# Making the one-hots of five counting sorts lane by lane, with the digit as a scalar per partition

## The chip, the cores and the metric

The kernel runs on one core of one Trainium2 chip. The metric is device time in microseconds (us) of a whole execution, as the median of several runs. Times inside the kernel come from one profiled execution, counted from the start of its span. The engines are TensorE (PE; PEld is its weight load), VectorE (DVE), ScalarE (ACT), GpSimd (POOL) and SyncE (SP); a trailing q marks an engine's own queue.

## The reference, cut to what matters

The program is a small network on graphs: a typed attention over the 50,000 edges of 3125 nodes, a mixture of experts with an attention over edges, a gated recurrent network with six steps of message passing over the same edges, and another mixture of experts whose router is an attention over 32,768 edges and loops. The core of what the change touches is the sum over the edges of each node:

```python
def _segment_sum(src, seg, n):
    return jax.ops.segment_sum(src, seg, n)
...
x_flat = x.reshape(M, Dc)
h = (x_flat @ W_gat).reshape(M, HEADS, NUM_EXPERTS)
...
e_max = jax.ops.segment_max(e, dst, num_segments=M)
ee = jnp.exp(e - e_max[dst])
denom = jax.ops.segment_sum(ee, dst, num_segments=M)
```

The reference needs no order of the edges. The kernel sorts them, so that the edges of a node lie together: each edge is packed into a 32-bit word, and the words are put in order by two passes of a counting sort, a low digit and a high digit of the destination.

## The kernel before, in words

`rank_words` (L182 to L443) ranks the words of one list by one digit and leaves in `place_at` where each word goes. `scatter_words` (copies at L482 and L483, indirect DMAs at L486) or its looped form (L520, L521 and L524) then has POOL write the words there: a group takes 4 columns of words, with two copies (of the places and of the words) and four indirect DMAs.

The words lie in 128 partitions by `chunks` columns, and the columns are cut into 8 lanes. A turn takes one column of 4 lanes (`width` 4, two `streams` in turn), so a list with 392 columns has 98 turns and one with 288 has 72. In each turn VectorE makes a one-hot `hot` of 4 lanes times `digits` values in bf16 (`one_hot`, L292 to L294): a tensor_tensor compares the lane's digit, broadcast along the values, with the row of counts `count` (0, 1, 2, ...), broadcast over the lanes. There are two loops over the turns:

- The histogram: TensorE adds the one-hots of all words with a matrix of ones (L400) and VectorE turns the counts into a start for each lane and digit (L309 to L336).
- The rank pass: VectorE makes the same one-hots again, TensorE adds a marked one-hot to the running starts (L420), VectorE's `find` takes the maximum of each lane (a tensor_reduce, L349), which is the place of the lane's word, and TensorE takes the mark off and adds the lane's counts. `finish` (L357 to L360) unpacks the places of some columns and lets POOL scatter them.

`hot` has 4 buffers, so a loop has 4 turns; the first 4 are written out and the others are a hardware loop (`stepped`, L93 to L105) with the column in a register. With `keep` all one-hots stay in memory, all turns are written out, and the rank pass makes none. With `room` the last `stay` turns of the histogram are written out (L302 to L305), their one-hots stay in `kept`, and the rank pass makes only the others.

There are five rankings, each in a stage of its own between two barriers of all engines:

- B, about 13 to 185 us: `hgt_rank0`, 128 digits, 98 turns, `keep`.
- C, 185 to 411 us: `cell_rank`, 126 digits, 98 turns, with a rank pass of 98 more one-hots. POOL scatters the words of B beside it. Behind the rank pass TensorE turns weights of the gated network (L2515), which ScalarE copies (L2544).
- F, 709.5 to 1013 us: `hgt_rank1`, 201 digits (so 804 elements a one-hot), 98 turns of which 32 stay; the rank pass makes 66. POOL scatters the cell's words (`cell_sorted`) and then this ranking's.
- G, 1013 to 1101 us: `gat_rank0`, 64 digits, 72 turns, and 72 in the rank pass.
- H, 3813 to 3935 us: `gat_rank1`, 51 digits, 72 turns, and 72 in the rank pass; behind it on VectorE a layer norm of the nodes (L805 to L821).

In each engine's part the order of the work is the order in the code; semaphores tie the engines: `hot_ready` counts the one-hots, `hist_done` and `rank_moved` free the buffers, `rank_ready` and `reduced` pass the rank pass's banks back and forth.

Elsewhere, `sum_cells` (L2384 and L2386) also makes one-hots, each with one tensor_scalar whose scalar is a pointer to a column.

Of the kernel before, what the change touches and what calls it, by code (L numbers as in the profile page):

```python
# [17 lines left out]
BF16 = mybir.dt.bfloat16  # L18
# [3 lines left out]
ALU = mybir.AluOpType  # L22
# [3 lines left out]
P = 128  # L26
# [66 lines left out]
def stepped(eng, n, per, step):  # L93

    for b in range(per):
        step(b, b, 0, True)
    whole = n // per
    if whole > 1:
        with eng.Fori(1, whole, 1) as i:
            for b in range(per):  # L100
                step(i * per + b, b, i, False)
    for b in range(n - whole * per):
        step(whole * per + b, b, whole, False)
# [78 lines left out]
def rank_words(g, tag, words, place_at, words_in, out_dram, chunks, out_chunks, digits, digit_ops, per_tile, align=7,  # L182
# [10 lines left out]
    streams, width = 2, 4  # L193
    lanes = streams * width
    runs = chunks // lanes
    turns = streams * runs
    hots = turns if keep else 4
    size = width * digits
    stay = room.shape[1] * room.shape[2] * 2 // size // hots * hots if room is not None else 0
# [15 lines left out]
    def sb(name, shape, dt=F32):  # L215
        return ctx.enter_context(nc.sbuf_tensor(f"{tag}_{name}", shape, dt))

    t0 = place_at
    t1 = sb("t1", [P, chunks], I32)
    digit = sb("digit", [P, chunks], BF16)  # L220
    hot = sb("hot", [P, hots, width, digits], BF16)
    place = t1[:, :].bitcast(F32)
    total = sb("total", [P, digits])
# [16 lines left out]
    hot_ready = g.sem(f"{tag}_hot_ready")  # L240
# [11 lines left out]

    by_lane = digit[:, :].rearrange("p (q j) -> p q j", q=lanes)
    place_lane = place[:, :].rearrange("p (q j) -> p q j", q=lanes)
    count = g.count_bf[:, 0:digits].unsqueeze(1).to_broadcast([P, width, digits])

    def lanes_of(b):
        return slice(b % streams * width, (b % streams + 1) * width)

    def column(i, b):  # L260
        return bass.ds(i * (hots // streams) + (b // streams + lead), 1)

    def bank_of(b, k):
        return rank[:, b % streams * banks + k, 0:side * digits]

    def hot_of(b, k):
        return hot[:, b % hots, k * side:(k + 1) * side, :].rearrange("p l d -> p (l d)")

    def staying(t, k=0, n=width):
        at = t * size + k * side * digits  # L270
        return room[:, :, :].rearrange("p c d -> p (c d)").bitcast(BF16)[:, at:at + n * digits]

    block = g.block
    @block.sync
    def _(sp):
        sp.dma_start(words[:, :], words_in).then_inc(loaded, 16)
        sp.wait_ge(filled, 1)
        sp.dma_start(out_dram.rearrange("(p c) o -> p (c o)", p=P), fill[:, :]).then_inc(padded, 16)
        sp.wait_ge(padded, 16)

    @block.vector
    def _(dve):
# [7 lines left out]
        ch.step(dve.tensor_copy(digit[:, :], t0[:, :]))  # L290

        def one_hot(i, b):  # L292
            dve.tensor_tensor(hot[:, b % hots, :, :], by_lane[:, lanes_of(b), column(i, b)].to_broadcast(
                [P, width, digits]), count, ALU.is_equal).then_inc(hot_ready, 1)  # L294

        def hist_step(t, b, i, first):
            if not first:
                dve.wait_ge(hist_done, t + (1 - hots))
            one_hot(i, b)

        stepped(dve, turns - stay, hots, hist_step)
        for t in range(stay):  # L302
            dve.tensor_tensor(staying(t).rearrange("p (l d) -> p l d", l=width),
                              by_lane[:, lanes_of(t), t // streams:t // streams + 1].to_broadcast([P, width, digits]),
                              count, ALU.is_equal).then_inc(hot_ready, 1)  # L305

        dve.wait_ge(hist_done, turns)
        for b in range(streams * banks):
# [29 lines left out]
        def rank_step(t, b, i, first):  # L338
            if not first:
                dve.wait_ge(rank_moved, t + (stay + 1 - hots))  # L340
            if not keep:
                one_hot(i, b)
            if stay or not (first and b < streams):
                find(t + (stay - streams), b, column(i, b - streams))

        def find(t, b, at_column):
            gate(dve, g, rank_ready, t + 1)
            at = b % streams * banks
            dve.tensor_reduce(place_lane[:, lanes_of(b), at_column].rearrange("p (k l) o -> p k (l o)", k=banks),  # L349
                              by_bank[:, at:at + banks, :, :], AX, ALU.max).then_inc(reduced, 1)  # L350
# [44 lines left out]
    @block.tensor  # L395
    def _(pe):
        def hist_step(t, b, i, first):
            pe.wait_ge(hot_ready, t + 1)
            for k in range(banks):
                mm = pe.matmul(bank_of(b, k), g.ones_bf[:, :], hot_of(b, k), start=first and b < streams, stop=True,  # L400
                               skip_group_check=True)
            mm.then_inc(hist_done, 1)

        stepped(pe, turns - stay, hots, hist_step)
        for t in range(stay):
            pe.wait_ge(hot_ready, turns - stay + t + 1)
            for k in range(banks):
                mm = pe.matmul(bank_of(t, k), g.ones_bf[:, :], staying(t, k, side), start=False, stop=True,
                               skip_group_check=True)
            mm.then_inc(hist_done, 1)  # L410
        pe.wait_ge(start_ready, 1)
        for b in range(streams):
            for k in range(banks):
                q = b * width + k * side
                pe.matmul(bank_of(b, k), g.ones[0:1, 0:P], start[0:1, q:q + side, :].rearrange("p l d -> p (l d)"),
                          start=True, stop=True)

        def weigh(b, by, stays=None):
            for k in range(banks):
                mm = pe.matmul(bank_of(b, k), by[:, :], hot_of(b, k) if stays is None else staying(stays, k, side),  # L420
                               start=False, stop=True, skip_group_check=True)
            return mm

        def rank_step(t, b, i, first):
            if first and b < streams and stay:
                move(stay - streams + b, b, stay - streams + b)
            elif not (first and b < streams):
                move(t + (stay - streams), b - streams)
            if not keep:
                pe.wait_ge(hot_ready, t + (turns + 1))  # L430
            weigh(b, mark).then_inc(rank_ready, 1)

        def move(t, b, stays=None):
            pe.wait_ge(reduced, t + 1)
            weigh(b, g.from_bf, stays)
            weigh(b, unmark, stays).then_inc(rank_moved, 1)

        for t in range(stay):
            if t >= streams:
                move(t - streams, t, t - streams)  # L440
            weigh(t, mark, t).then_inc(rank_ready, 1)
        stepped(pe, turns - stay, hots, rank_step)


# [112 lines left out]
def rank_edges(g, e, n, room=None, plan=None):  # L557

    digits, digit_ops, per_tile = sort_plan(g, e)[n]
    words_in = e.once.rearrange("(p c) o -> p (c o)", p=P) if n else e.packed[:, :]  # L560
    rank_words(g, f"{e.tag}_rank{n}", e.words, e.place, words_in, e.sorted if n else e.once, e.raw_chunks,
               e.room if n else e.raw_chunks, digits, digit_ops, per_tile, 7,
               e.typed and n == 0, room, plan)
# [1719 lines left out]
def rank_cells(g, e, packed):  # L2283

    def digit(ch, words, t0, t1):
        ch.step(ch.eng.tensor_scalar(t0[:, :], words[:, :], 7, 31, ALU.logical_shift_right, ALU.bitwise_and))
        cell_group(ch, t1, t0)
        ch.step(ch.eng.tensor_scalar(t0[:, :], words[:, :], NODE_BITS + 7, 31, ALU.logical_shift_right,
                                     ALU.bitwise_and))
        ch.step(ch.eng.scalar_tensor_tensor(out=t0[:, :], in0=t0[:, :], scalar=float(e.per_dst), in1=t1[:, :],  # L2290
                                            op0=ALU.mult, op1=ALU.add))
        ch.step(ch.eng.tensor_scalar(t0[:, :], t0[:, :], float(e.bins), None, ALU.min))

    rank_words(g, "cell_rank", e.words, e.place, packed[:, :], e.sorted, e.raw_chunks, e.room, e.bins + 1, digit, 1,
               8)
# [1343 lines left out]
```

## Time and profile before

| what | us |
|---|---|
| median of 3 runs | 7193.88 |
| lowest and highest | 7185.98, 7194.1 |
| the profiled execution's own time | 7178.99 |
| its span, first to last instruction | 7177.3 |
| VectorE busy in the span | 3444.1 (48%) |
| POOL busy in the span | 3307.4 (46%) |
| VectorE busy in C (226.0 us) | 189.1 |
| VectorE, POOL busy in F (303.8 us) | 256.4, 243.7 |
| VectorE, POOL busy in G (87.8 us) | 80.8, 64.0 |
| VectorE busy in H (121.5 us) | 100.6 |

The shares are means over stages with different limits. The profile is of one execution, whose own time is that of the third row; the runs of the first row are others.

### The profile page before, as it was taken

How to read it: one execution, taken by the hardware profiler on the slowest of the kernel's cores; microseconds unless marked ns; L12 is line 12 of the kernel's file. 1: busy time of each engine (PE TensorE's matmuls, PEld its weight loads, DVE VectorE, ACT ScalarE, POOL GpSimd, SP SyncE). 2: the span in 40 equal slices, each digit the busy share in tenths (PEclk: the TensorE clock that was granted, in tenths of full speed). 3: DMA queues.
4: the chain of work that ended last, by engine and by line, in shares of the span. 5: the costliest groups of instructions: out<-in, count | busy, mean ns of one | idle time of the engine just before them, and what ended most of it. 6: DMA issues, size and time to landing. Idle time of an engine off the chain costs nothing. (4 is left out here: it accounts for less than half of the span.)

```text
span 7177.3 us, 89121 instructions
## 1 busy us (share of the span) xinstructions
PE 5478.0 (76%) x24263; PEld 3280.4 (46%) x24271; DVE 3444.1 (48%) x8768; ACT 1815.0 (25%) x3395; POOL 3307.4 (46%) x3954
## 2 busy tenths in 40 slices
PE   7658757967737784992665899999999999766365
PEld 1124223433323333882222566666666665644254
DVE  7842983257787752113998433333333322344312
ACT  0011001112214411220786223223222323122111
POOL 3777877767777765766700533700000000077112
PEclk9779889988959996996996999999999999755587
DMA  3023002334413413672103522222222221100055
GB/s 111 16 57 96 1 2 80 94 111 131 131 37 102 119 29 107 190 198 75 20 1 136 130 79 92 84 87 83 92 83 88 85 81 64 34 8 8 11 183 166
DMA packets 511129, 592.86 MB, mean 83 GB/s; under 512 B 179281, under 2 KB 429852, under 8 KB 510844
## 3 DMA queue, kind: packets, MB, share of 16 engines
q1 hardware_dynamic: 394428, 445.71, 19.7%
q0 software_dynamic: 116416, 143.55, 8.3%
q8 instruction: 155, 2.54, 0.1%
q14 instruction: 130, 1.06, 0.1%
HBM read 398.49 MB, written 187.14 MB: 82 GB/s over the span
## 5 line engine op out<-in xcount | busy, mean ns | idle before, releaser
L2818 PE MATMUL gg_p_all<-gg_edges,gg_tail 128*128 128x384 bf16 (+2 forms) x2700 | 841.4, 312 | 0.0
L3026 DVE SCALAR_TENSOR_TENSOR gg_gates<-gg_into,gg_per_edge,gg_p_all 128x384 f32<-128x384 uint16 (+2 forms) x216 | 124.0, 576 | 1084.2 <-PE gg_p_all L2846 1084.2
L2818 PE MATMUL gg_p_all<-gg_edges,nodes 128*128 128x384 bf16 (+2 forms) x2700 | 602.8, 313 | 33.3 <-DMA gg_much_rows<-row_table,gg_who 28.4
L2818 PE MATMUL gg_p_all<-gg_edges,gg_main 128*128 128x384 bf16 (+2 forms) x2700 | 600.2, 312 | 25.4 <-DMA gg_much_rows<-row_table,gg_who 25.4
L3216 POOL DMA_INDIRECT gs_from_rows<-src_table,gat_src_row x312 | 295.0, 946 | 484.4 <-SPq L133 389.6
L2890 ACT CAST gg_edges<-gg_packed 128x3200 bf16<-128x3200 uint16 x150 | 427.9, 2853 | 219.9 <-DMA gg_packed<-cell_counts 219.9
L486 POOL DMA_INDIRECT hgt_once<-hgt_scatter_what,hgt_scatter_at x392 | 409.6, 1045 | 117.6 <-issue 88.0
L2441 PE MATMUL ce_p_cell<-ce_hot_at,e_picks 128*128 128x512 f16 (+1 forms) x1280 | 247.3, 320 | 280.3 <-DVE ce_hot_at L2386 212.8
L1182 POOL DMA_INDIRECT hs_keys<-kv_table,hgt_key_row x416 | 394.4, 948 | 144.9 <-issue 78.6
L486 POOL DMA_INDIRECT hgt_sorted<-hgt_scatter_what,hgt_scatter_at x392 | 397.5, 1014 | 117.4 <-issue 85.7
L3092 POOL DMA_INDIRECT gg_main<-row_table,gg_who x3 | 2.9, 954 | 928.7 <-DMA row_table<-gg_tail 928.7
L2846 PE MATMUL gg_p_all<-gg_message,gg_w 128*128 128x384 f32 (+2 forms) x1296 | 396.9, 456 | 16.6 <-ACT gg_message L2898 16.6
L2837 PE MATMUL gg_p_all<-state,gg_w 128*128 128x384 f32 (+2 forms) x1296 | 396.2, 456 | 1.1 <-DVE gg_move L3033 1.1
L1597 PE MATMUL ha_p_sum<-ha_weighted,ha_hot 128*128 128x258 f32 x832 | 293.1, 458 | 124.6 <-DVE ha_weighted L1543 103.7
L2906 ACT ACTIVATE gg_gates<-gg_gates,gg_b_both 128x384 f32<-128x384 f32 (+2 forms) x216 | 125.6, 584 | 998.9 <-DVE gg_gates L3026 998.9
L1123 PE MATMUL hq_p_rows<-q,hq_hot_t 128*128 x832 | 329.2, 484 | 37.6 <-issue 26.8
L1502 POOL DMA_INDIRECT ha_values<-kv_table,hgt_src_row x314 | 309.3, 985 | 102.0 <-issue 64.9
L2818 PEld LDWEIGHTS gg_p_all<-gg_edges,nodes 128*128 128x128 bf16 x2700 | 262.6, 98 | 187.7 <-DMA gg_much_rows<-row_table,gg_who 29.5
L524 POOL DMA_INDIRECT gat_once<-gat_scatter_what,gat_scatter_at x288 | 288.7, 1002 | 125.1 <-issue 64.3
L2818 PEld LDWEIGHTS gg_p_all<-gg_edges,gg_main 128*128 128x128 bf16 x2700 | 261.8, 98 | 178.0 <-DMA gg_much_rows<-row_table,gg_who 26.6
L2148 PE MATMUL e_p_hid<-e_xe,e_w 128*128 128x256 f32 x1472 | 332.1, 383 | 1.7 <-DMA e_b<-in_L_ffn_b_dram 0.8
L2818 PEld LDWEIGHTS gg_p_all<-gg_edges,gg_tail 128*128 128x128 bf16 x2700 | 265.5, 98 | 141.8 <-issue 4.2
(597 smaller groups left out, 11456.6 us busy)
## 6 DMA issues: line engine op xcount, KB each, us to landing
gg_packed<-cell_counts SPq DMA_DIRECT2D x150, 800.0 KB, 4.4
e_w<-in_L_ffn_W_dram SPq DMA_DIRECT2D x64, 1024.0 KB
kv_table<-hp_kr SPq DMA_DIRECT2D x50, 1024.0 KB
e_w<-in_L_ffn_W_dram SPq DMA_DIRECT2D x56, 512.0 KB
cell_counts<-cell_acc SPq DMA_DIRECT2D x5, 4000.0 KB
row_table<-nodes SPq DMA_DIRECT2D x42, 384.0 KB
row_table<-gg_tail SPq DMA_DIRECT2D x84, 192.0 KB
row_table<-gg_main SPq DMA_DIRECT2D x42, 384.0 KB
```

What stands on the lines that cost most here:

```text
L486: pool.indirect_dma_start(out=out_dram, out_offset=bass.IndirectOffsetOnAxis(ap=at[:, b:b + 1], axis=0), in_=what[:, b:b + 1], in_offset=N ...
L524: pool.indirect_dma_start(out=out_dram, out_offset=bass.IndirectOffsetOnAxis(ap=at[:, b:b + 1], axis=0), in_=what[:, b:b + 1], in_offset=N ...
L1123: pe.matmul(p_rows[:, k % 2:k % 2 + 1, 0:width], hot_t[:, k % deep, :], values[:, bass.ds(tile, 1), :], start=True, stop=True).then_inc(fo ...
L1182: pool.indirect_dma_start(out=keys[:, at:at + 2, :].rearrange("p k d -> p (k d)") if both else keys[:, at, :], out_offset=None, in_=kv_tab ...
L1502: pool.indirect_dma_start(out=values[:, b, :], out_offset=None, in_=by_value, in_offset=bass.IndirectOffsetOnAxis(ap=e.src_row[:, c:c + 1] ...
L1597: pe.matmul(p_sum[:, b, 0:wide], hot[:, b, :], weighted[:, b, :], start=True, stop=True).then_inc(summed, 1)
L2148: mm = pe.matmul(p_hid[:, (c * pairs + m // 2) % 4, m % 2, :], w1_sb[:, k, h, m * P:(m + 1) * P], xe[:, c % 2, h, :], start=h == 0, stop=h ...
L2818: pe.matmul(p_all[:, half, 0:n], part_of(step, t, part)[:, half * P:(half + 1) * P], edges[:, turn % 2, t, 0:n], start=t == 0 and part == ...
L2837: pe.matmul(p_all[:, bank, 0:n], w[:, h, col + k * P:col + (k + 1) * P], state[:, h, own], start=h == 0, stop=bank == NH and h == halves - 1)
L2846: mm = pe.matmul(p_all[:, bank, 0:n], w[:, h, col + k * P:col + (k + 1) * P], message[:, h, 0:n], start=bank == NX and h == 0, stop=h == h ...
L2890: act.copy(edges[:, turn % 2, :, j * P:(j + 1) * P], packed[:, n % deep, :, :]).then_inc(s["spread"], 1)
L3216: pool.indirect_dma_start(out=from_rows[:, c % SLOTS, :], out_offset=None, in_=src_table, in_offset=bass.IndirectOffsetOnAxis(ap=e.src_row ...
```

## The change

In all five rankings a turn's one-hot is made by four tensor_scalars, one for each lane: each compares the row of counts, no longer broadcast, with the lane's digit, read as a scalar per partition. The digits are kept in f32 instead of bf16. Each of the four adds one to `hot_ready`, and TensorE waits for four times the count.

```diff
-    digit = sb("digit", [P, chunks], BF16)
+    digit = sb("digit", [P, chunks])
...
-    count = g.count_bf[:, 0:digits].unsqueeze(1).to_broadcast([P, width, digits])
+    count = g.count_bf[:, 0:digits]
...
+    def make_hots(dve, to, b, at_column):
+
+        for k in range(width):
+            q = b % streams * width + k
+            dve.tensor_scalar(to[:, k, :], count, by_lane[:, q, at_column], None, ALU.is_equal).then_inc(hot_ready, 1)
...
         def one_hot(i, b):
-            dve.tensor_tensor(hot[:, b % hots, :, :], by_lane[:, lanes_of(b), column(i, b)].to_broadcast(
-                [P, width, digits]), count, ALU.is_equal).then_inc(hot_ready, 1)
+            make_hots(dve, hot[:, b % hots, :, :], b, column(i, b))
...
         for t in range(stay):
-            dve.tensor_tensor(staying(t).rearrange("p (l d) -> p l d", l=width),
-                              by_lane[:, lanes_of(t), t // streams:t // streams + 1].to_broadcast([P, width, digits]),
-                              count, ALU.is_equal).then_inc(hot_ready, 1)
+            make_hots(dve, staying(t).rearrange("p (l d) -> p l d", l=width), t, slice(t // streams, t // streams + 1))
...
-            pe.wait_ge(hot_ready, t + 1)
+            pe.wait_ge(hot_ready, t * width + width)
...
-            pe.wait_ge(hot_ready, turns - stay + t + 1)
+            pe.wait_ge(hot_ready, (turns - stay + t + 1) * width)
...
-                pe.wait_ge(hot_ready, t + (turns + 1))
+                pe.wait_ge(hot_ready, t * width + (turns + 1) * width)
```

## Rows read from the trace of the kernel before

**Rows 1.** The page's head: the span.
```profile
span 7177.3 us, 89121 instructions
```
**Rows 2.** Timeline, last work of stages B, C, F, G, H: start, duration, [idle before <-releaser].
```profile
178.10 0.27 DVE L774 MEMSET nodes<- 128x256 f32 x1 [0.23 <-DVE hgt_place L360]
...
386.26 1.08 ACT L2544 COPY gw_w<-gw_p_turn 128x512 f32<-128x512 f32 x2 [189.27 <-PE gw_p_turn L2515]
...
410.76 0.19 POOL L482 COPY hgt_scatter_at<-hgt_place 128x8 uint16<-128x8 uint16 x1 [11.40 <-SPq L133]
...
709.52 0.19 POOL L482 COPY cell_scatter_at<-cell_place 128x8 uint16<-128x8 uint16 x1 [17.26 <-POOLq L138]
...
987.05 0.24 DVE L360 SCALAR_TENSOR_TENSOR hgt_place<-hgt_rank_t,hgt_place 128x80 int32<-128x80 int32 x1
...
1013.25 0.19 POOL L482 COPY hgt_scatter_at<-hgt_place 128x8 uint16<-128x8 uint16 x1 [8.16 <-ACTq L133]
...
1099.20 0.46 DVE L360 SCALAR_TENSOR_TENSOR gat_place<-gat_rank_t,gat_place 128x288 int32<-128x288 int32 x1
...
1101.12 0.19 POOL L482 COPY hgt_scatter_at<-hgt_place 128x8 uint16<-128x8 uint16 x1 [7.13 <-POOLq L138]
...
3898.52 12.21 DVE L805 BATCH_NORM_STATS2 ln_stats<-nodes  x25 [0.44 <-DVE gat_place L360]
```
**Rows 3.** Timeline of VectorE, the histograms of B, F, G and H.
```profile
16.73 59.09 DVE L293 TENSOR_TENSOR hgt_rank_hot<-hgt_rank_digit,count_bf 128x512 bf16<-128x512 bf16 x98
...
773.24 29.10 DVE L303 TENSOR_TENSOR kept<-hgt_rank_digit,count_bf 128x804 bf16<-128x804 bf16 x32
...
1016.03 24.25 DVE L293 TENSOR_TENSOR gat_rank_hot<-gat_rank_digit,count_bf 128x256 bf16<-128x256 bf16 x72
...
3819.20 20.78 DVE L293 TENSOR_TENSOR gat_rank_hot<-gat_rank_digit,count_bf 128x204 bf16<-128x204 bf16 x64 [0.17 <-PE gat_rank_rank L400]
```
**Rows 4.** Timeline of VectorE in the cell sums (durations run on into the next instruction).
```profile
3600.03 0.26 DVE L2384 TENSOR_SCALAR e_picks<-cell_place,cell_src_lo 128x128 f16<-128x128 f16 x1
3600.19 0.39 DVE L2386 TENSOR_SCALAR ce_hot_at<-cell_place,cell_at 128x640 f16<-128x640 f16 x1
3600.49 0.49 DVE L2404 TENSOR_TENSOR cell_acc<-cell_acc,ce_part 128x640 uint16 x1
```
**Rows 5.** Timeline of VectorE: a loop of one instruction; two instructions inside a loop.
```profile
3912.88 12.45 DVE L821 TENSOR_SCALAR nodes<-nodes,ln_mean,ln_rstd  x25 [0.34 <-DVE ln_rstd L819]
...
6354.27 0.20 DVE L3236 TENSOR_SCALAR edge_feats<-gs_from_rows 128x64 f32 x1
6354.42 0.20 DVE L3239 SCALAR_TENSOR_TENSOR att<-gs_both 128x16 f32 x1
```
**Rows 6.** Timeline of POOL: first copies of neighbouring scatter groups, at three places.
```profile
805.69 0.20 POOL L482 COPY cell_scatter_at<-cell_place 128x8 uint16<-128x8 uint16 x1
...
811.06 0.20 POOL L482 COPY cell_scatter_at<-cell_place 128x8 uint16<-128x8 uint16 x1
...
3067.20 0.20 POOL L520 COPY gat_scatter_at<-gat_place 128x8 uint16<-128x8 uint16 x1
...
3073.07 0.21 POOL L520 COPY gat_scatter_at<-gat_place 128x8 uint16 x1
...
3480.20 0.20 POOL L520 COPY gat_scatter_at<-gat_place 128x8 uint16 x1
...
3486.47 0.33 POOL L520 COPY gat_scatter_at<-gat_place 128x8 uint16 x1
```
**Rows 7.** Timeline of VectorE: the same one-hot in neighbouring loops, G and H.
```profile
1085.72 0.43 DVE L293 TENSOR_TENSOR gat_rank_hot<-gat_rank_digit,count_bf 128x256 bf16<-128x256 bf16 x1
...
1088.55 0.43 DVE L293 TENSOR_TENSOR gat_rank_hot<-gat_rank_digit,count_bf 128x256 bf16<-128x256 bf16 x1
...
3881.84 0.37 DVE L293 TENSOR_TENSOR gat_rank_hot<-gat_rank_digit,count_bf 128x204 bf16<-128x204 bf16 x1 [0.17 <-PE gat_rank_rank L420]
...
3884.65 0.37 DVE L293 TENSOR_TENSOR gat_rank_hot<-gat_rank_digit,count_bf 128x204 bf16<-128x204 bf16 x1 [0.17 <-PE gat_rank_rank L420]
```

## The prediction

> **What bounds the kernel now.** I read the page first for the span [rows 1], then VectorE's timeline through the five rankings, and then the timeline of all engines at the end of each stage, because a stage is closed by a barrier and only its last engine counts. I call the stages B (hgt ranking 0), C (cell ranking), F (hgt ranking 1), G (gat ranking 0) and H (gat ranking 1, then a layer norm).
>
> At the stage ends the reader is to see who was last [rows 2]. In B it is VectorE: a memset follows its ranking 0.23 us later, and the load behind that closes the stage. In C ScalarE sat idle for 189.27 us, until TensorE had done the ranking's last matmul and turned the weights; POOL has been done for 11.40 us when the next stage starts. In F POOL ends last: VectorE is done at 987.29, POOL's last work ends 8.16 us ahead of the next stage's first copy at 1013.25, that is at 1005.09, so VectorE has 17.8 us to spare. In G VectorE ends last, at 1099.66, POOL 7.13 us ahead of 1101.12, at 1093.99. In H the layer norm starts 0.44 us behind the ranking on the same engine. So VectorE's chain of one-hots and reduces sets the end of B, C, G and H at once, and F ends with POOL's scatter, which runs beside it.
>
> **What the change does.** One tensor_tensor for four lanes becomes four tensor_scalars, each with a scalar pointer. The matmuls, the reduces and every wait keep their place; TensorE's waits count to four times the value and are released by the fourth instruction, as they are now by the only one. The cast L290 writes f32 instead of bf16: five casts, each beside others of 0.3 to 0.6 us, which I put at nothing (at most 1 us together). No DMA is added or moved. What changes is the price of a turn's one-hot: 438 turns in the five histograms (98 in B, C and F, 72 in G and H) and 308 in the rank passes (98 in C, 66 in F, 72 in G and H; B keeps its one-hots).
>
> **Price of a turn now.** Long runs of back-to-back one-hots, divided by their count [rows 3]: 128 digits 59.09/98 = 0.603 us, 201 digits 29.10/32 = 0.909, 64 digits 24.25/72 = 0.337, 51 digits 20.78/64 = 0.325. The first two differ by 292 elements and 0.306 us: 1.05 ns an element, so a fixed 0.066 us per instruction; 126 digits come to 0.595.
>
> **Price of a turn after.** No ranking uses a tensor_scalar with a pointer, but the cell sums do, f16 in and f16 out [rows 4]. From one start to the next, 128 elements take 3600.19 − 3600.03 = 0.16 us and 640 take 3600.49 − 3600.19 = 0.30. That is 0.27 ns an element and a fixed 0.125 us. The element costs a quarter of today's, the fixed part is paid four times: 4 × 0.16 = 0.64 for 128 and 126 digits, 4 × 0.18 = 0.72 for 201, 4 × 0.143 = 0.57 for 64, 4 × 0.139 = 0.56 for 51. The gain is only in 201 digits; break-even on these prices lies near 140 digits.
>
> **What the sequencer adds.** All but B's turns and 32 of F's stand in loops of four turns with the column in a register. A loop of one small instruction turns in 12.45/25 = 0.50 us, and two small dynamic instructions start 0.15 apart [rows 5]. So I charge 0.15 as the least price of a dynamic tensor_scalar (it lifts G and H to 0.60 a turn) and 0.50 − 0.14 = 0.36 for each turn of a loop, where VectorE has no long instruction to hide it behind. Today these long instructions do hide it: 64 digits run at 0.337 through 17 loop turns. The bounds are 0 and these values; I take them in full, because 16 tensor_scalars of 0.16 leave a sequencer of 0.15 no lead.
>
> **The sum, by stage.**
> - B: 98 × (0.64 − 0.603) = +3.6, all on the path.
> - C: 196 × (0.64 − 0.595) = +8.8, and 23 loop turns × 0.36 = +8.3 in the histogram: +17.1. The mixed loop's reduces cover its loop turns.
> - F: the histogram gains 98 × 0.189 = 18.5 and pays 15 × 0.36 = 5.4; the rank pass gains 66 × 0.189 = 12.5. VectorE ends 25.6 earlier, at 961.7. POOL then must follow. Its group (two copies, four indirect DMAs) takes 5.37 us alone (805.69 to 811.06), and on average (1005.09 − 709.52)/42 = 7.04 beside today's one-hots [rows 2, 6]. Beside the cell sums, where tensor_scalars and 16-bit adds keep VectorE busy, a looped group takes 6.27 (3480.20 to 3486.47) against 5.87 without them (3067.20 to 3073.07) [rows 6]: 0.4 more. So I take 5.37 + 0.38 = 5.75: 42 × 5.75 = 241.5, POOL ends at 951.0, and with its 8.2 us behind the last DMA the stage could end at 959.2. VectorE's 961.7, and 1.5 to the next stage as in G, give 963.2: −50. I take −45, as the two hold each other up at the finishes. Bounds: −54 with POOL last, 0 with POOL as slow as today.
> - G: histogram 72 × 0.60 + 17 × 0.36 = 49.3 against 24.3, +25.0. A loop of the rank pass, four one-hots and four reduces of the same size, takes 1088.55 − 1085.72 = 2.83 [rows 7]; after, 4 × (0.60 + 0.337) + 0.36 = 4.11; +1.28 × 18 = +23. Together +48; POOL's 5.7 us of slack lie on the other side and give nothing.
> - H: histogram 49.3 against 72 × 0.325 = 23.4, +25.9. The mixed loop takes 3884.65 − 3881.84 = 2.81, with two waits of 0.17 for TensorE in it [rows 7], so a reduce costs 2.81/4 − 0.325 − 0.085 = 0.29; after, 4 × (0.60 + 0.29) + 0.36 = 3.92, with the waits covered; +1.11 × 18 = +20. Together +46.
>
> Sum: 3.6 + 17.1 − 45 + 48 + 46 = +70. The profiled execution took 7178.99 us (span 7177.3), so 7249; it lies 14.9 below the median of the runs shown, so 7264 on the median's scale.
>
> **Rivals.**
> - *Engine time alone counts.* Loop turns and dispatch hide behind the queue ahead of VectorE. B +3.6, C +8.8, F −50, G 72 × (0.57 − 0.337) + 18 × 0.80 = +31, H +27: +20, 7215. For it: today's loops show no gap at 64 digits [rows 3]. Against it: the 0.50 of a one-instruction loop [rows 5].
> - *Rows of odd length lose the fast rate.* 201 and 51 bf16 elements put every second lane on a 2-byte boundary; all tensor_scalars of [rows 4] have even rows. At half the rate (0.546 ns) 201 digits cost 0.94 a turn, F gives −14, the sum is +101, 7295. At today's 1.05 ns they cost 1.34, VectorE ends F near 1064 (+52), and 51 digits add 144 × 0.11 = 16: +183, 7377. No row here decides it.
> - *POOL stays as slow as today.* A tensor_scalar might hold it up as much as a tensor_tensor does; then F gives 0: +115, 7309. Against it speaks the 0.4 us beside the cell sums [rows 6].
> - *The fixed cost is small (faster).* If a tensor_scalar paid the 0.066 us that a tensor_tensor shows, and 0.10 to dispatch, four lanes of 128 would take 0.40: B −19.5, C 196 × −0.193 + 8.3 = −29.5, F −54, G +19, H +17: −67, 7127. It decides from a fixed cost of 0.095 down, which is where +70 and −67 balance. For it: the tensor_tensor's own price [rows 3]. Against it: the 0.16 of [rows 4].
>
> To that last rival: [rows 4] show a fixed 0.125 us. The Trainium skill ("VectorE: DVE Perf Modes", section on the TRN2 errata) says that VectorE pays a fixed extra latency with every instruction, so that many small tiles pay it each time, and advises tiles of 512 elements or more; that speaks against this change, and the trace agrees in kind. Its table has 58 cycles at 0.96 GHz for the fixed part, 0.060 us, by which the sum would be about −81 (an estimate from that page).
>
> To the odd rows: the same page, section on mode 2×_1P, asks for 4-byte alignment of packed 16-bit data, by which 201 digits would go as in that rival; no run here has shown an odd row yet.
>
> **How the numbers follow.** The sum as worked out 0.48, with its own range 7235 to 7290 (0.015 us either way on the dispatch of G's and H's 1152 tensor_scalars is 17; F by the two bounds' near halves 15); engine time alone 0.16; odd rows at half rate 0.08, at today's rate 0.07; POOL slow 0.10; small fixed cost 0.11. A measurement of this kernel tells 0.2%, 14 us, from no change. Faster by more has 0.11, the last rival; within it 0.05, the lower end of "engine time alone", whose 7215 lies 21 above; slower 0.84. The range 7200 to 7340 leaves out the faster rival and the odd rows at today's rate, 0.18. The predicted time is 7264.
>
> **What would show it.** Right: tensor_scalars of 128 and 126 digits 0.16 apart and of 201 digits 0.18 in the straight-line part; gaps of about 0.36 at each loop turn of the histograms in C, G and H; C longer by 17, F by −45, G by 48, H by 46; POOL's groups in F under 6 us, and VectorE last there. Wrong: a spacing under 0.10 or over 0.20, loops without gaps, odd lanes slower than even ones, or POOL's groups still near 7 us.

## The result, and the profile after

The changed kernel took 7242.16 us (median of 4 runs, 7239.89 to 7244.22) against 7193.06 for the kernel before (7185.98 to 7194.1, one run more than in the table ahead of the prediction): a ratio of 1.007, interval 1.0053 to 1.0088, some 49 us slower. The forecast was slower, 7264, with the range 7200 to 7340.

The page's head after, which answers to [rows 1]:

```profile
span 7242.4 us, 92973 instructions
```

The profiled execution after took 7244.22 us, the one before 7178.99: 65 apart, more than the medians, as the one before lay 15 under its median. The stages tell where the time went. Timeline of the engines after, the start of each stage and the last work in it, answering to [rows 2]:

```profile
189.70 0.60 DVE L290 MEMSET cell_rank_fill<- 128x656 int32 x1 [7.02 <-PEq L138]
...
431.10 0.19 POOL L485 COPY hgt_scatter_at<-hgt_place 128x8 uint16<-128x8 uint16 x1 [19.31 <-SPq L133]
...
730.33 0.42 DVE L290 MEMSET hgt_rank_fill<- 128x432 int32 x1 [9.66 <-PEq L138]
...
982.60 0.24 DVE L363 SCALAR_TENSOR_TENSOR hgt_place<-hgt_rank_t,hgt_place 128x80 int32<-128x80 int32 x1
...
983.87 0.19 POOL L485 COPY hgt_scatter_at<-hgt_place 128x8 uint16<-128x8 uint16 x1 [22.44 <-POOLq L138]
...
1112.60 0.46 DVE L363 SCALAR_TENSOR_TENSOR gat_place<-gat_rank_t,gat_place 128x288 int32<-128x288 int32 x1
...
1114.92 3.47 DVE L946 MEMSET kept<- 128x4096 f32 x1 [1.86 <-PEq L138]
...
3963.58 12.22 DVE L808 BATCH_NORM_STATS2 ln_stats<-nodes  x25 [0.44 <-DVE gat_place L363]
```

A stage is counted from VectorE's first instruction in it to its first one in the next stage (H to VectorE's copy of `state` behind the layer norm), before and after alike:

| stage | before, us | after, us | change | forecast |
|---|---|---|---|---|
| B | 172.6 | 176.7 | +4.1 | +3.6 |
| C | 225.7 | 241.7 | +16.0 | +17.1 |
| F | 303.7 | 253.7 | −50.0 | −45 |
| G | 88.7 | 130.9 | +42.3 | +48 |
| H | 114.9 | 156.8 | +41.9 | +46 |
| sum | | | +54.3 | +70 |

What the profile after has beyond these 54.3 lies almost all between G and H, where nothing was changed: 2711.4 us before, 2721.7 after, and 2713 to 2725 in the profiles of the experiments. So 54.3 is the change's own, and the medians' 49 agrees with it within their interval (38 to 63 us).

The reader is to see who is last in F now: VectorE's last instruction at 982.60, and POOL idle for 22.44 us when the next stage's first copy comes at 983.87, so POOL ended at 961.4. Before, POOL was last.

VectorE's timeline after, answering to [rows 3], for the histograms of B, C, F (both parts) and H (two of its loops):

```profile
16.94 63.79 DVE L264 TENSOR_SCALAR hgt_rank_hot<-count_bf,hgt_rank_digit 128x128 bf16<-128x128 bf16 x392
...
204.41 69.85 DVE L264 TENSOR_SCALAR cell_rank_hot<-count_bf,cell_rank_digit 128x126 bf16<-128x126 bf16 x392
...
734.06 50.23 DVE L264 TENSOR_SCALAR hgt_rank_hot<-count_bf,hgt_rank_digit 128x201 bf16<-128x201 bf16 x264
784.20 24.38 DVE L264 TENSOR_SCALAR kept<-count_bf,hgt_rank_digit 128x201 bf16<-128x201 bf16 x128
...
3851.61 2.46 DVE L264 TENSOR_SCALAR gat_rank_hot<-count_bf,gat_rank_digit 128x51 bf16<-128x51 bf16 x16 [0.20 <-issue]
3854.28 2.46 DVE L264 TENSOR_SCALAR gat_rank_hot<-count_bf,gat_rank_digit 128x51 bf16<-128x51 bf16 x16 [0.20 <-issue]
```

In B, written out, an instruction takes 63.79/392 = 0.163 us (forecast 0.16), 0.65 a turn against 0.603. In F it is 0.190 on average, 0.76 a turn against 0.909. In H the idle 0.20 us stand at every turn of the loop, with nothing to wait for: the gap that the forecast charged, at 0.36 us.

POOL's scatter groups after, in F's histogram and in its rank pass, answering to [rows 6]:

```profile
741.64 0.20 POOL L485 COPY cell_scatter_at<-cell_place 128x8 uint16<-128x8 uint16 x1
...
747.17 0.20 POOL L485 COPY cell_scatter_at<-cell_place 128x8 uint16<-128x8 uint16 x1
...
890.95 0.21 POOL L485 COPY hgt_scatter_at<-hgt_place 128x8 uint16<-128x8 uint16 x1
...
896.32 0.21 POOL L485 COPY hgt_scatter_at<-hgt_place 128x8 uint16<-128x8 uint16 x1
```

Groups stand 5.53 and 5.37 us apart, next to the 5.37 of POOL alone. They fell in C as well, and there it bought nothing: POOL's 11.40 us of idle time ahead of the next stage [rows 2] became 19.31.

### The profile page after: what moved, and what is told of

It is laid out like the page before. It is cut to its first block and busy times, and to the rows that moved or that the text cites. A ratio compares the mean times of both kernels' runs of the same rounds, so it can differ in the third digit from the quotient of the medians.

```text
span 7242.4 us, 92973 instructions
## 1 busy us (share of the span) xinstructions
PE 5508.1 (76%) x24263; PEld 3296.4 (46%) x24271; DVE 3528.6 (49%) x11006; ACT 1815.7 (25%) x3395; POOL 3212.6 (44%) x3954
## 5 line engine op out<-in xcount | busy, mean ns | idle before, releaser
L489 POOL DMA_INDIRECT hgt_once<-hgt_scatter_what,hgt_scatter_at x392 | 387.9, 989 | 117.8 <-issue 88.2
```

The lines of the kernel that those rows point to most:

```text
L489: pool.indirect_dma_start(out=out_dram, out_offset=bass.IndirectOffsetOnAxis(ap=at[:, b:b + 1], axis=0), in_=what[:, b:b + 1], in_offset=N ...
```

## The experiments

Theory: a tensor_scalar has a fixed price near 0.125 us that is paid four times a turn, so only long lanes gain; loops of short instructions pay for each turn of the loop; and F gains at two ends, VectorE's chain and POOL's scatter, of which the later sets the stage. Rivals: F's gain comes from the stages ahead of it, or from VectorE's time alone; the small lanes are slow by dispatch, not by the engine.

**Only F, and all but F.** Each ranking gets the new or the old form by its name:

```diff
-    digit = sb("digit", [P, chunks])
+    lane_hist, lane_rank = tag == "hgt_rank1", tag == "hgt_rank1"
+    per_hist, per_rank = (width if lane_hist else 1), (width if lane_rank else 1)
...
+        if not lane_wise:
+            dve.tensor_tensor(to, all_lanes[:, lanes_of(b), at_column].to_broadcast([P, width, digits]),
+                              count_all, ALU.is_equal).then_inc(hot_ready, 1)
+            return
```

> Only hgt ranking 1 (stage F, 201 digits) makes its one-hots lane by lane; the other four rankings keep the tensor_tensor. Theory (each stage pays by its own digits: four instructions cost less than one only where the lane is long, and F also frees POOL): F 254 us long as in the changed kernel (303.7 before), B, C, G and H as before (172.6, 225.7, 88.7, 114.9), the time some 50 us under before, about 7143. Rival (F gains because the earlier stages were changed too, as POOL comes to it with less work left): F stays over 290 and the time is within 14 us of before.

Measured: 7138.66 us (5 runs) against 7185.11 (9 runs), a ratio of 0.9933, interval 0.992 to 0.9947: 46 us faster than the kernel before and some 100 faster than the changed one (104 by the medians of two sets of runs, 96 when each is taken against the kernel before of its own set). F is 253.0 us long, the other four within 1 us of before. This is the version to keep.

> All rankings but hgt ranking 1 lane by lane. Theory: F as before (303.7 us), B +4, C +16, G +42, H +42, so +104 us, about 7297. Rival (the stages' losses are bound to F's change): the four stages lose less than 80 together.

Measured: 7291.61 us, a ratio of 1.015 (1.0135 to 1.0166), +106; F 303.7, B +4.5, C +16.1, G +42.3, H +42.3, 105 together. The stages pay each for itself.

**F's two ends.** The lines above with `lane_hist` or `lane_rank` set to False. From here on each kernel ran once, so the argument goes by the stages of its profile, and a kernel's time is that of one execution.

> Only the histogram of hgt ranking 1 lane by lane; its rank pass and all other rankings with tensor_tensor. Theory (F's gain is the later of two ends: VectorE's chain, and POOL's scatter, whose groups cost 9.06 us beside a tensor_tensor of 804 elements and 5.5 beside tensor_scalars): VectorE ends 14 earlier, POOL's groups fall to 5.5 in the histogram and stay at 7.2 in the rank pass, POOL ends at about 971, F 270 us long, 34 less. Rival (F gains only VectorE's own time): F 14 less, 289.

> Only the rank pass of hgt ranking 1 lane by lane (66 turns); its histogram and all other rankings with tensor_tensor. Theory (two ends): VectorE ends 10.5 earlier, POOL's groups stay at 9.06 in the histogram and fall to 5.45 in the rank pass, POOL ends at about 974, F 272 us long, 31 less; with the other half alone 34 less, so the two halves together would give 65 where the change gave 50. Rival (VectorE's own time): F 10.5 less, 293.

POOL's timeline with the histogram alone lane by lane: two groups in the histogram, two in the rank pass, and the next stage's first copy:

```profile
756.13 0.20 POOL L497 COPY cell_scatter_at<-cell_place 128x8 uint16<-128x8 uint16 x1
...
761.66 0.20 POOL L497 COPY cell_scatter_at<-cell_place 128x8 uint16<-128x8 uint16 x1
...
938.53 1.01 POOL L497 COPY hgt_scatter_at<-hgt_place 128x8 uint16<-128x8 uint16 x1
...
945.77 1.02 POOL L497 COPY hgt_scatter_at<-hgt_place 128x8 uint16<-128x8 uint16 x1
...
981.81 0.19 POOL L497 COPY hgt_scatter_at<-hgt_place 128x8 uint16<-128x8 uint16 x1 [8.15 <-POOLq L138]
```

and with the rank pass alone:

```profile
761.43 1.03 POOL L497 COPY cell_scatter_at<-cell_place 128x8 uint16<-128x8 uint16 x1
...
770.51 1.02 POOL L497 COPY cell_scatter_at<-cell_place 128x8 uint16<-128x8 uint16 x1
...
915.35 0.20 POOL L497 COPY hgt_scatter_at<-hgt_place 128x8 uint16<-128x8 uint16 x1
...
920.73 0.20 POOL L497 COPY hgt_scatter_at<-hgt_place 128x8 uint16<-128x8 uint16 x1
...
983.02 0.19 POOL L497 COPY hgt_scatter_at<-hgt_place 128x8 uint16<-128x8 uint16 x1 [8.16 <-POOLq L138]
```

Groups go from 5.53 to 7.24 us in the one and from 9.08 to 5.38 in the other, exactly where the form changes, and a POOL copy from 0.20 to 1.02. F measured 270.1 and 273.0 us, as expected 270 and 272: 34 and 31 less. Together they would be 64; the change gave 50, as then POOL ends 21 us ahead and VectorE's chain closes the stage. The rival (VectorE's own time alone) is out by 19 and 20 us. The kernels took 7148.24 and 7146.49 us, against 7185.11 before.

**The loop turns.** VectorE's histograms written out, in the changed kernel:

```diff
-        stepped(dve, turns - stay, hots, hist_step)
+        for t in range(turns - stay):
+            hist_step(t, t % hots, t // hots, t < hots)
```

> The changed kernel with VectorE's histogram turns written out in all rankings instead of the loop of four turns (the rank passes stay loops). Theory (inside the loops the instructions are already at engine speed, and only the turn of the loop costs, some 0.2 us each): the histograms fall to their straight spacing, C 392 x 0.163 = 63.9 us (69.9 in the changed kernel), F 392 x 0.183 = 71.7 (74.5), G 288 x 0.146 = 42.0 (46.5), H 288 x 0.142 = 40.9 (46.4): 18 us less together. Rival 1 (the prediction's dispatch of 0.15 sets the pace of the small ones): G and H stay at 43.2 or more and are equal. Rival 2 (waiting for TensorE's buffers costs it): no change.

VectorE's timeline, the histograms of C, G and H:

```profile
205.27 64.09 DVE L264 TENSOR_SCALAR cell_rank_hot<-count_bf,cell_rank_digit 128x126 bf16<-128x126 bf16 x392
...
981.30 43.38 DVE L264 TENSOR_SCALAR gat_rank_hot<-count_bf,gat_rank_digit 128x64 bf16<-128x64 bf16 x288
...
3830.59 41.09 DVE L264 TENSOR_SCALAR gat_rank_hot<-count_bf,gat_rank_digit 128x51 bf16<-128x51 bf16 x288
```

C fell from 69.9 to 64.1, G from 46.5 to 43.4, H from 46.4 to 41.1. F stayed at 74.5, a miss of the expectation: with 0.18 us an instruction its loop turns were hidden. What lies over 392 × 0.182 there is VectorE's own loss beside POOL: of 2.9 us nearly all falls on steps (from one start to the next) during which POOL ran an indirect DMA, some of 0.20 to 0.25, and the 35 steps with POOL idle or copying average 0.182. G missed its 42.0 in the same way: its steps are 0.146, and 1.3 us of longer ones stand beside POOL's DMAs. A loop turn cost 5.76/23 = 0.25 us in C, 0.19 in G, 0.31 in H. The pace inside is the engine's: 41.09/288 = 0.143 for 51 elements, under the 0.15 of the dispatch rival, and the commonest step inside H's loops had been 0.142 already. G alone, 43.4, would have left that rival standing (43.2 or more); H, and G and H being unequal, rule it out. In one execution this kernel took 7231.15 us against 7242 of the changed kernel.

**The fixed price.** B's lanes in two halves, in the changed kernel:

```diff
-            dve.tensor_scalar(to[:, k, :], count, by_lane[:, q, at_column], None, ALU.is_equal).then_inc(hot_ready, 1)
+            for a in range(0, digits, digits // parts):
+                some = slice(a, a + digits // parts)
+                dve.tensor_scalar(to[:, k, some], count[:, some], by_lane[:, q, at_column], None,
+                                  ALU.is_equal).then_inc(hot_ready, 1)
```

> The changed kernel with each lane of hgt ranking 0 (stage B) made in two halves of 64 digits: eight tensor_scalars a turn, the same elements. Theory (a fixed 0.125 us per instruction and 0.27 ns an element): a half costs 0.1425, the histogram of B goes from 63.8 to 784 x 0.1425 = 111.7 us, B 48 us longer. Rival (the price goes mostly by elements): under 80 us.

```profile
16.83 114.43 DVE L268 TENSOR_SCALAR hgt_rank_hot<-count_bf,hgt_rank_digit 128x64 bf16<-128x64 bf16 x784
```

That row is B's histogram on VectorE's timeline: 0.146 us for a half, 0.163 for a whole lane (the row of B above). The second 64 elements cost 0.017, so 0.129 us is there whatever the length. B grew by 50.9 us, the kernel to 7295.39.

**What stops POOL.** Four tensor_tensors a turn in F, one for each lane, in place of the tensor_scalars:

```diff
-            dve.tensor_scalar(to[:, k, :], count, by_lane[:, q, at_column], None, ALU.is_equal).then_inc(hot_ready, 1)
+            dve.tensor_tensor(to[:, k, :], by_lane[:, q, at_column].to_broadcast([P, digits]), count,
+                              ALU.is_equal).then_inc(hot_ready, 1)
```

> The kernel before with only hgt ranking 1 made lane by lane, but by four tensor_tensors of 201 elements (bf16 digit broadcast) instead of tensor_scalars. Price by the fixed 0.066 us and 1.05 ns an element: 0.277 each, 1.11 a turn (0.909 in one piece), VectorE ends F some 33 us later. It tells what holds POOL up. Theory 1 (POOL waits for the end of the instruction at work, so the length of one instruction counts): POOL's groups beside the histogram fall from 9.06 to about 6 us, as beside the 0.337 us instructions of gat ranking 0, VectorE ends last and F is about 336 less 0 to 2 us. Theory 2 (the form counts: a tensor_tensor shuts POOL out however short it is, a tensor_scalar doesn't): the groups stay at 9 us.

VectorE's price was as worked out (392 in 109.1 us, 0.278 each), but neither theory held. I call such a row of VectorE instructions back to back a train. POOL's timeline, and the first part of the train on VectorE's:

```profile
716.04 0.96 POOL L502 DMA_INDIRECT cell_sorted<-cell_scatter_what,cell_scatter_at  x1 [0.30 <-issue]
...
717.94 1.09 POOL L502 DMA_INDIRECT cell_sorted<-cell_scatter_what,cell_scatter_at  x1 [0.28 <-POOL cell_scatter_what L499]
719.33 105.52 POOL L502 DMA_INDIRECT cell_sorted<-cell_scatter_what,cell_scatter_at  x1 [0.30 <-issue]
825.15 0.95 POOL L502 DMA_INDIRECT cell_sorted<-cell_scatter_what,cell_scatter_at  x1 [0.30 <-issue]
```
```profile
714.94 73.51 DVE L272 TENSOR_TENSOR hgt_rank_hot<-hgt_rank_digit,count_bf 128x201 bf16<-128x201 bf16 x264
```

One indirect DMA, otherwise about 1 us on POOL, stood for 105.52 us, until the histogram was over. The train didn't hold POOL off from its start: it began at 714.94, and the DMAs at 716.04 and 717.94 still took 0.96 and 1.09 us. Nor was a DMA held in this run's rank pass, which has the same tensor_tensors with a reduce behind each four: groups took 5.6 to 9.6 us there. F became 374.4 us (+71), the kernel 7252.72.

Then two lanes to a tensor_tensor (`to[:, k:k + 2, :]`, two a turn), and tensor_scalars that read the f32 row of counts (`count = g.count_f[:, 0:digits]`), both in F alone, histogram and rank pass:

> As the run with four tensor_tensors a turn in hgt ranking 1 alone, but with two tensor_tensors of two lanes (402 elements) each: 0.066 + 402 x 1.05 ns = 0.488 each, 0.976 a turn, VectorE's histogram 95.7 us (88.9 before). With one lane per tensor_tensor POOL stood still for the whole histogram, with four lanes its groups take 9.06 us. Theory A (POOL is shut out by back-to-back tensor_tensors the more, the shorter they are): groups well over 9.06 us, F longer than 315. Theory B (only the form with one lane shuts POOL out; with rows inside an instruction POOL gets in): groups of 9 us or less, F about 311.

> Only hgt ranking 1 lane by lane with tensor_scalars, as in the kernel with that alone, but comparing an f32 row of counts instead of a bf16 one. Estimate at half the rate per element: 0.125 + 201 x 0.54 ns = 0.234 each, 0.93 a turn, VectorE's histogram 92 us (88.9 before, 74.3 with the bf16 row). Theory 1 (POOL is free beside tensor_scalars because they read only one row from memory beside the pointer, whatever their length): groups of 5.5 to 6 us although VectorE is as busy and as slow as with tensor_tensors; VectorE ends last, at about 990, F 284, some 20 less than before. Theory 2 (POOL is free because the bf16 tensor_scalars are short, 0.18): groups of 9 us or more and F over 300.

With pairs POOL's groups took 6.36 us beside the histogram, less than with four lanes in one instruction: theory A is out, and theory B's 311 for F was too high by 21, as VectorE was last and F 289.6; one execution took 7175.5 against 7191.73. POOL's timeline with pairs:

```profile
768.24 0.20 POOL L498 COPY cell_scatter_at<-cell_place 128x8 uint16<-128x8 uint16 x1
...
774.60 0.20 POOL L498 COPY cell_scatter_at<-cell_place 128x8 uint16<-128x8 uint16 x1
```

With the f32 row POOL stood still again, though the instructions were tensor_scalars of 0.234 us:

```profile
719.83 87.87 POOL L501 DMA_INDIRECT cell_sorted<-cell_scatter_what,cell_scatter_at  x1 [0.30 <-issue]
```

F was 329.4 (+26), the kernel 7216.78: theory 2 by its F, but with the longer pairs letting POOL in, length can't be it. So neither tensor_tensor against tensor_scalar nor the length decides. Three trains in one kernel, each in a histogram beside POOL: tensor_tensors by lane in C and G, and in F tensor_scalars with `counts[k % 2]`, the bf16 and the f32 row in turn:

> Three trains of one-lane instructions in the histograms beside POOL's scatter, the rank passes and the other rankings with the tensor_tensor of before. In C four tensor_tensors of 126 elements a turn (estimate 0.198 us each, 78 us for the histogram, inside a loop), in G four of 64 (0.133 each), in F tensor_scalars that compare the f32 row and the bf16 row in turn (0.234 and 0.182). Seen so far beside an even train: POOL stands still for the whole of it with tensor_tensors of 201 elements (0.278) and with f32 tensor_scalars (0.234), and runs at 5.5 us a group with bf16 tensor_scalars (0.182) and at 6.35 with tensor_tensors of 402 elements (0.488). Theory A (POOL is shut out by an even train without breaks, whatever the instruction, and any break lets it in): C and G, with a break at each loop turn, let POOL work, and F, uneven, too: groups under 9 us everywhere. Theory B (the form decides: one-row tensor_tensors and f32 tensor_scalars hold it off by themselves): POOL stands still in C and G, as it did in F, and F's groups are over 9 us.

POOL's timeline in C, in F (two groups) and in G (two DMAs, then two groups):

```profile
204.85 75.67 POOL L507 DMA_INDIRECT hgt_once<-hgt_scatter_what,hgt_scatter_at  x1 [0.30 <-issue]
...
785.97 0.20 POOL L503 COPY cell_scatter_at<-cell_place 128x8 uint16<-128x8 uint16 x1
...
791.68 0.28 POOL L503 COPY cell_scatter_at<-cell_place 128x8 uint16<-128x8 uint16 x1
...
1047.96 3.62 POOL L507 DMA_INDIRECT hgt_sorted<-hgt_scatter_what,hgt_scatter_at  x1 [0.30 <-issue]
...
1054.81 0.96 POOL L507 DMA_INDIRECT hgt_sorted<-hgt_scatter_what,hgt_scatter_at  x1 [0.30 <-issue]
...
1062.51 0.28 POOL L503 COPY hgt_scatter_at<-hgt_place 128x8 uint16<-128x8 uint16 x1
...
1068.05 0.26 POOL L503 COPY hgt_scatter_at<-hgt_place 128x8 uint16<-128x8 uint16 x1
```

POOL stood still in C for 75.67 us and worked in F (5.71 a group) and, but for one DMA of 3.62 us, in G (5.54). The kernel took 7235.31 us. VectorE's timeline shows two differences between C and G, the length of an instruction and the breaks:

```profile
201.15 78.53 DVE L277 TENSOR_TENSOR cell_rank_hot<-cell_rank_digit_bf,count_bf 128x126 bf16<-128x126 bf16 x392
...
1046.28 6.91 DVE L277 TENSOR_TENSOR gat_rank_hot<-gat_rank_digit_bf,count_bf 128x64 bf16<-128x64 bf16 x48
1053.53 2.48 DVE L277 TENSOR_TENSOR gat_rank_hot<-gat_rank_digit_bf,count_bf 128x64 bf16<-128x64 bf16 x16 [0.34 <-issue]
1056.36 2.49 DVE L277 TENSOR_TENSOR gat_rank_hot<-gat_rank_digit_bf,count_bf 128x64 bf16<-128x64 bf16 x16 [0.34 <-issue]
```

In C 392 in one piece, 0.200 each, its loop turns hidden; in G 0.135 each, and from 1053.19 on a break of 0.34 at each loop turn. Both expectations missed in part: A for C, whose breaks weren't there, B for F and G. G's DMAs didn't wait for a break each: the one at 1054.81 took its 0.96 us inside an unbroken piece of 2.48. The one at 1047.96 was held until 1051.58; the steps of the 48 one-hots beside it, an even 0.135 from 1047 on, reach 0.23 and 0.20 at 1050.84 and 1051.07, behind the 32nd one-hot, where a loop turn lies. These rows fit a DMA that is caught beside an even train and goes on once the train is broken; not every DMA is caught. This run can't tell whether G's shorter instructions help as well. The last run makes the break by hand: one memset of a single column behind each turn's four tensor_tensors in F's histogram.

```diff
+        dve.memset(blank[:, spot:spot + 1], 0.0).then_inc(hot_ready, 1)
```

> As the run with four tensor_tensors of 201 elements a turn, in the histogram of hgt ranking 1 alone (the rank pass as before), with one memset of a single column behind each turn's four, which reads nothing. Theory A (POOL stands still only beside a train without breaks; an instruction that reads no memory lets it in once a turn): POOL works in the histogram, with a wait of about a turn of 1.2 us for each of a group's six instructions at most, so groups of 6 to 12 us, and F is set by VectorE or a late POOL at 320 to 345. Theory B (the one-row tensor_tensors hold POOL off as such): one DMA again stands for over 100 us and F is over 370.

POOL's timeline in that histogram, and the first memset on VectorE's:

```profile
761.27 0.39 POOL L501 COPY cell_scatter_at<-cell_place 128x8 uint16<-128x8 uint16 x1
...
767.49 0.37 POOL L501 COPY cell_scatter_at<-cell_place 128x8 uint16<-128x8 uint16 x1
```
```profile
717.06 0.06 DVE L276 MEMSET hgt_rank_blank<- 128x1 f32 x1
```

A group took 6.22 us where a DMA stood for 105 us without the break, F 299.5, the kernel 7180.05 against 7180.5 before. The memset cost VectorE 2 us in all (111.0 against 109.1), so the break needn't be idle time. F came out under the 320 to 345 of the expectation: VectorE's histogram grew by 22 us, but VectorE had stood idle for the last 26 us of F before. Theory A holds for tensor_tensors of one row, in that a break keeps POOL going. It wasn't tried whether a break also helps beside the f32 tensor_scalars, nor whether another instruction than a memset does. It stays open why one DMA is caught and those before it are not, why the bf16 tensor_scalars, also back to back in the written-out part of F, let POOL in at 5.5 us a group, and why tensor_tensors of two and four rows did without a break.

## Why the prediction was right, and where its sizes were off

- *Price of an instruction.* Forecast 0.16 for 128 and 126 elements, 0.18 for 201, 0.143 for 64; measured 0.163, 0.182 (the step of those in F beside which POOL ran no DMA), 0.146, and 0.143 for 51 against 0.139. The row of the cell sums carried over, and the halves in B showed the fixed part, 0.129 us against 0.125. That rules out the faster rival, which needed 0.095 or less. (The −81 for a fixed 0.060 us doesn't follow from the prediction's own terms: against its −67 only B and C would move, by 7 together, to −74.)
- *Odd rows.* 201 bf16 elements, every second lane on a 2-byte boundary, took 0.182, 51 took 0.143, both on the line of the even ones. That rival is out at either rate. The Trainium skill's "Vector Engine (DVE) Microarchitecture Reference", section 5.1, states that 4-byte alignment makes no difference, and these rows agree; the 4-byte alignment that the Trainium skill's "VectorE: DVE Perf Modes", section on mode 2×_1P, asks for was not needed here.
- *F.* The two ends were right. VectorE's chain, from the stage's start to its last instruction, took 277.6 us before and 252.5 after: 25.1 less, forecast 25.6; two errors cancel in it, as the histogram gained 14.4 for 13.1 and the rank pass 10.5 for 12.5. POOL's groups were forecast at 5.75 and took 5.4 to 5.7. The 5 us that the forecast held back for mutual waiting weren't lost, so the stage gave the −50 of the working. The group that the forecast read as POOL alone (805.69) ran beside short VectorE work; with VectorE idle, from 989.01 to 994.38, a group took the same 5.37.
- *Loop turns and dispatch: the terms that were mis-sized.* The forecast charged 0.36 us for each loop turn and lifted every dynamic instruction of G and H to 0.15. Written out, the loop turn proved to cost 0.19 to 0.31, and the pace was the engine's 0.143 to 0.146. G came to +42.3 for +48: its histogram to +22.3 for +25.0, its rank pass to +20.5 for +23. H came to +41.9 for +46: +23.0 for +25.9, and +19.0 for +20. In C no idle gap shows in the row of the histogram; there the turn stands in longer steps. In F the 15 turns cost VectorE next to nothing, while POOL's work cost it 3 us instead.
- *Loops of the rank passes.* G's loop was forecast at 4.11 us and took 1064.54 − 1060.46 = 4.08, H's at 3.92 and took 3927.72 − 3923.87 = 3.85:

```profile
1060.46 0.67 DVE L264 TENSOR_SCALAR gat_rank_hot<-count_bf,gat_rank_digit 128x64 bf16<-128x64 bf16 x4
...
1064.54 0.67 DVE L264 TENSOR_SCALAR gat_rank_hot<-count_bf,gat_rank_digit 128x64 bf16<-128x64 bf16 x4
...
3923.87 0.66 DVE L264 TENSOR_SCALAR gat_rank_hot<-count_bf,gat_rank_digit 128x51 bf16<-128x51 bf16 x4
...
3927.72 0.66 DVE L264 TENSOR_SCALAR gat_rank_hot<-count_bf,gat_rank_digit 128x51 bf16<-128x51 bf16 x4
```

That closeness is luck in part. With the engine's 0.146 and 0.143, and reduces of 0.337 and 0.29, the two loops are 3.68 and 3.45 us; the other 0.40 in each is more than the 0.19 and 0.31 that a turn cost in the histograms, and no run took it apart.

- *C.* +16.0 for +17.1 also hides two errors: the histogram paid 11.6 for 12.7 and the rank pass 6.4 for 4.4, 18.0 in all, and the stage's rest, from ScalarE's first copy of the turned weights on, took 1.9 less than before.
- *The sum.* +70 forecast, +54 in the stages, +49 in the medians. Of the 15 between forecast and stages, F has 5, G 6, H 4 and C 1. "Engine time alone" (+20) would have had no gaps at the loop turns; the 0.20 us of H's rows, and the 14 us that C, G and H gave back when written out, rule it out.
- *POOL as slow as today* was ruled out, but with less room than the forecast had it: the f32 row, the same instruction on another type, would have brought it on. The forecast took POOL's price from a row whose tensor_scalars were 16-bit as well, and that was luck as much as reading.

## What to carry to other kernels

Splitting one VectorE instruction into four pays only if what the faster form saves on the elements exceeds three more fixed prices: here 201 elements a lane gained and 128 and fewer lost, so the form is to be chosen for each size, and the version with only the 201-digit ranking changed beats the kernel before by 46 us and the changed one by some 100. Where POOL scatters beside a long train of VectorE instructions, look at POOL's single instructions: if one stands for the length of the train, a break in each turn may be worth more than a faster train. Here one memset a turn, 2 us of VectorE in all, took F from 374.4 to 299.5 (the two runs differ in the rank pass too, but its groups took nearly the same, 7.3 and 7.2 us); that only brought F back to about the 303.7 of the kernel before, and the bf16 tensor_scalars, with 253.0, needed no break. An engine freed in a stage that it doesn't close buys nothing, as in C.

## What the runs showed of the hardware

- POOL beside VectorE, per group of two copies and four indirect DMAs: 5.37 us alone, 5.5 to 5.7 beside bf16 tensor_scalars of 201, 6.36 beside tensor_tensors of two rows of 201, 9.06 beside four rows of 201. One DMA was held for 105.52, 87.87 and 75.67 us, after others had passed, beside back-to-back tensor_tensors of one row of 201, f32 tensor_scalars of 201, and tensor_tensors of one row of 126. These rows agree in kind with the Trainium skill ("SBUF — State Buffer", section "Who interferes with whom"), which has GpSimd share a port pair with VectorE, one shutting the other out for the whole of an instruction; here a DMA, once held, stayed so over hundreds of them. The same section of the Trainium skill counts tensor_scalar, in its fast forms, among those that can take the pair; beside the bf16 ones here POOL lost only 0.1 to 0.3 us a group, and the measurement decides.
- A loop turn with 16 short VectorE instructions costs 0.19 to 0.31 us, and nothing that shows when they take 0.18 us or more each (F's histogram took 74.5 us as a loop and written out).
- A tensor_scalar with an f32 row of 201 took 0.234 us against 0.182 with bf16: 0.26 ns more per element, so half the rate.
